# Moving the input statistics, their normalisation and v's product to other head steps of a cross-attention and expert kernel

**Profile.** How to read it: one execution, slowest core, us unless ns; L and a number is a source line. 1 busy time by engine, 2 the same in 40 slices (tenths; PEclk the granted TensorE clock), 3 DMA queues, 4 the chain that set the end, 5 groups by cost and what they waited for, 6 DMA issues and landing times. The chain is left out here.

```text
span 1283.6 us, 34888 instructions
## 1 busy us (share of the span) xinstructions
PE 1237.6 (96%) x10458; PEld 1021.7 (80%) x10458; DVE 769.3 (60%) x2413; ACT 673.0 (52%) x1573; POOL 674.1 (53%) x1039
## 2 busy tenths in 40 slices
PE   7899999999999999999999998999999999999997
PEld 6667777777777777777777666999999999999996
DVE  3668989989899898998989886112112112111111
ACT  4367677676776767677676662332322323323322
POOL 5346676676766667666676635333433433434322
PEclk9999999999999999999999999999999999999999
DMA  7356565665656656566664547999999999999992
GB/s 192 100 146 179 142 176 154 176 175 148 176 152 169 174 159 170 160 165 165 165 177 133 143 142 239 263 311 311 321 329 337 336 331 327 326 321 327 319 298 54
DMA packets 402902, 275.58 MB, mean 215 GB/s; under 512 B 25952, under 2 KB 388192, under 8 KB 402848
## 3 DMA queue, kind: packets, MB, share of 16 engines
q1 hardware_dynamic: 390560, 256.01, 70.4%
q0 software_dynamic: 12288, 18.88, 6.5%
HBM read 221.88 MB, written 52.43 MB: 214 GB/s over the span
## 5 line engine op out<-in xcount | busy, mean ns | idle before, releaser
L960 DVE TENSOR_REDUCE mx<-sm_ps 128x2 f32<-128x512 f32 x512 | 340.1, 682 | 38.2 <-PE sm_ps L498 35.1
L832 ACT ACTIVATE prob<-st_ps 128x512 f32<-128x512 f32 x512 | 296.5, 595 | 51.8 <-PE st_ps L508 44.0
L1365 POOL DMA_INDIRECT out<-prob,idx x64 | 101.9, 1592 | 250.4 <-DVE prob L1169 209.4
L498 PE MATMUL sm_ps<-k_stack,q_stack 96*128 96x256 bf16 x1024 | 198.7, 275 | 13.8 <-DVE mx L960 9.7
L508 PE MATMUL st_ps<-q_stack,k_stack 98*128 98x256 bf16 x1024 | 196.1, 273 | 1.9 <-DVE mx L960 0.6
L899 ACT ACTIVATE prob<-st_ps,b1c 128x128 f32<-128x128 f32 x256 | 73.1, 368 | 159.1 <-PE st_ps L740 159.1
L899 ACT ACTIVATE prob<-sm_ps,b1c 128x128 f32<-128x128 f32 x256 | 73.0, 369 | 157.4 <-PE sm_ps L740 157.4
L521 PE MATMUL av_ps<-prob,v_ones 128*32 128x256 f32 x2048 | 137.6, 386 | 0.0
L498 PEld LDWEIGHTS sm_ps<-k_stack,q_stack 96*128 96x128 bf16 x1024 | 80.5, 98 | 68.8 <-DVE mx L960 29.0
L1153 DVE TENSOR_SCALAR pick<-picks 128x128 fp32r (+1 forms) x64 | 14.5, 227 | 195.4 <-PE wd_ps L754 97.7
L740 PEld LDWEIGHTS sm_ps<-prob,w1r 128*128 128x128 f32 x1024 | 119.3, 192 | 2.4 <-DVE prob L1151 0.8
(11 more groups left out here) (195 smaller groups left out, 2264.1 us busy)
## 6 DMA issues: line engine op xcount, KB each, us to landing
w1r<-in_L_ffn_w SPq DMA_DIRECT2D x64, 1024.0 KB, 7.1
w2r<-in_L_ffn_w SPq DMA_DIRECT2D x128, 512.0 KB, 5.7
q_dram<-q_parts SPq DMA_DIRECT2D x32, 384.0 KB, 2.8
k_dram<-k_parts SPq DMA_DIRECT2D x32, 384.0 KB, 3.2
q_stack<-q_dram SPq DMA_DIRECT2D x64, 192.0 KB, 3.3
k_stack<-k_dram SPq DMA_DIRECT2D x64, 192.0 KB, 3.3
rows_dram<-rows SPq DMA_DIRECT2D x32, 320.0 KB, 2.5
xb<-in_x SPq DMA_DIRECT2D x32, 256.0 KB, 3.6
```

Of the source, the lines that this page charges most:

```text
L498: last = mm(sm_ps[h % 2][:, t], q_stack[p][0:ROWS, h, t * P:(t + 1) * P], k_stack[p][0:ROWS, h, :], start=True, stop=True)
L832: nc.scalar.activation(prob[quad % 2][:, s % 4], st_ps[s % 2][:], ACT.Exp, scale=float(HD) ** -0.5).then_inc(prob_s, 1)
L960: v.tensor_reduce(mx[b1_.parity][:, :, s], sm_ps[s % 2][:], AX.X, ALU.max).then_inc(mx_s, 1)
L1365: g.indirect_dma_start(out_rows[:, :], bass.IndirectOffsetOnAxis(ap=idx[r][:], axis=0), y[r % YS], None, compute_op=ALU.add).then_inc(y_ou ...
```

**Starting point.**

| | us |
|---|---|
| median of 3 runs (1278.53 to 1281.86) | 1280.18 |
| profiled execution | 1285.92 |
| its span | 1283.6 |
| TensorE matmul busy | 1237.6 (96%) |
| TensorE weight load busy | 1021.7 (80%) |
| VectorE busy | 769.3 (60%) |
| ScalarE busy | 673.0 (52%) |
| GpSimd busy | 674.1 (53%) |
| VectorE busy from 130 to 700 us | 515.57 of 570 |

**Task.**

```python
# x: (32, 256, 256) float32, ctx_768: (32, 256, 192) float32
def _L0_xattn_ref(x, cond, q_w, q_b, kv_w, kv_b, proj_w, proj_b):   # 16 heads of 16
    q = (x @ q_w + q_b).reshape(B, N, H, hd).transpose(0, 2, 1, 3)
    kv = (cond @ kv_w + kv_b).reshape(B, condN, 2, H, hd)
    k = kv[:, :, 0].transpose(0, 2, 1, 3)
    v = kv[:, :, 1].transpose(0, 2, 1, 3)
    attn = jax.nn.softmax(jnp.einsum('bhnd,bhmd->bhnm', q * scale, k), axis=-1)
    out = jnp.einsum('bhnm,bhmd->bhnd', attn, v).transpose(0, 2, 1, 3).reshape(B, N, C)
    return out @ proj_w + proj_b
...
x = x + _L0_xattn_ref(_layernorm(x), ctx_768, ...)
x = x + _L0_ffn_ref(_layernorm(x), ...)   # 64 experts of 256 -> 1024 -> 256, top 3, 128 slots each
```

**Patch.** The statistics of the input of a batch were made on VectorE in steps 7 and 8 of the iteration before the batch's own. They are now made in step 14 of the iteration before that. The normalisation on GpSimd moves from step 12 to step 5 of the iteration before the batch's own. The first two batches keep the old places. The product that makes v, with its copy on ScalarE, moves from step 11 to step 12.

```diff
--- before.py
+++ after.py
@@ -90,6 +90,11 @@
 
 
 NONE = Batch(-5, 0)
+
+
+def starts(b):
+
+    return isinstance(b.n, int) and b.n < 2
 
 
 def wait(engine, semaphore, value):
@@ -607,7 +612,7 @@
                         project(wk, c_parts[b0.parity], k_p, K_PASSES, k_bank(b0))
                         if b0.first:
                             warm(24)
-                    if s == 11 and b1_.valid:
+                    if s == 12 and b1_.valid:
                         wait(pe, neg2_s, b1_.n * 2 + 1)
                         for t in range(NT):
                             last = product(wa_ps[:, t], c_parts[b1_.parity], wv, slice(t * P, (t + 1) * P), slice(0, D), V_PASSES)
@@ -920,6 +925,7 @@
                 b0, b1_, b2_, b3, b4 = (batch(pair, odd, lag) for lag in range(5))
                 if part == "front":
                     nxt, b1_, b2_, b3, b4 = (NONE,) * 5
+                nx2 = NONE if part == "front" else batch(pair, odd, -2)
                 fresh = b0.valid and part != "back"
 
                 def neg_second(b, hf):
@@ -939,6 +945,18 @@
                     for half in range(2):
                         v.scalar_tensor_tensor(left[:, half, :], bank[:, half], bias[:, half:half + 1],
                                                parts[:, order[0], half, :], ALU.add, ALU.subtract).then_inc(done, 1)
+
+                def input_stats(b):
+
+                    wait(dve, x_in[b.parity], (b.half + 1) * DMA)
+                    wait(dve, mv1_s, b.n * NT)
+                    for t in range(NT):
+                        v.bn_stats(stats1[:, t, :], xb[b.parity][:, t, :]).then_inc(stats1_s, 1)
+                    wait(dve, ln1_s, b.n * 3)
+                    wait(dve, stats1_s, b.n * NT + NT)
+                    settle(dve)
+                    for t in range(NT):
+                        v.bn_aggr(mv1[:, t, :], stats1[:, t, :]).then_inc(mv1_s, 1)
 
                 def nearest_free(r):
 
@@ -1009,17 +1027,10 @@
                         v.reciprocal(zrec[:], zsum[:]).then_inc(zrec_s, 1)
                     if s == 7 and fresh:
                         rest(k1_s, kb, k_parts, K_ORDER, kr_s, qp_s, 0 if b0.first else b0.n * 2 + 2, k_bank(b0), k_left(b0))
-                    if s == 7 and nxt.valid:
-                        wait(dve, x_in[nxt.parity], (nxt.half + 1) * DMA)
-                        wait(dve, mv1_s, nxt.n * NT)
-                        for t in range(NT):
-                            v.bn_stats(stats1[:, t, :], xb[nxt.parity][:, t, :]).then_inc(stats1_s, 1)
-                    if s == 8 and nxt.valid:
-                        wait(dve, ln1_s, nxt.n * 3)
-                        wait(dve, stats1_s, nxt.n * NT + NT)
-                        settle(dve)
-                        for t in range(NT):
-                            v.bn_aggr(mv1[:, t, :], stats1[:, t, :]).then_inc(mv1_s, 1)
+                    if s == 7 and nxt.valid and starts(nxt):
+                        input_stats(nxt)
+                    if s == 14 and nx2.valid and not starts(nx2):
+                        input_stats(nx2)
                     if s == 8 and b3.valid:
                         wait(dve, proj_p, b3.n + 1)
                         wait(dve, xrb_s, b3.n + 1)
@@ -1253,6 +1264,9 @@
                         wait(pool, xr_in[b3.parity], (b3.half + 1) * DMA)
                         g.tensor_tensor(xr[b3.parity][:], xr[b3.parity][:],
                                         pb[:].unsqueeze(1).to_broadcast([P, NT, D]), ALU.add).then_inc(xrb_s, 1)
+                    if s == 5 and nxt.valid and not starts(nxt):
+                        wait(pool, xT_p, nxt.n)
+                        norm(nxt, mv1, rstd1, xb[nxt.parity], lambda t: xn[:, t, :], mv1_s, ln1_s, xn_s)
                     if s == 6 and b0.valid:
                         split(q_parts, Q_ORDER, qr_s, q_out, qp_s)
                     if s == 7 and last:
@@ -1295,7 +1309,7 @@
                     if s == 10 and b3.valid:
                         wait(pool, rows_out[b3.parity], b3.half * DMA)
                         norm(b3, mv2, rstd2, x1, lambda t: rows[b3.parity][:, t, 0:D], mv2_s, ln2_s, rx_s)
-                    if s == 12 and nxt.valid:
+                    if s == 12 and nxt.valid and starts(nxt):
                         wait(pool, xT_p, nxt.n)
                         norm(nxt, mv1, rstd1, xb[nxt.parity], lambda t: xn[:, t, :], mv1_s, ln1_s, xn_s)
                     if s == 13 and b4.valid and not last:
```

**Outcome.** About level: a run takes 0.26% more time than it did.

The changed kernel takes 1282.8 us (median of 12 runs, 1281.01 to 1286.31) against 1278.95 us for the kernel before (12 runs, 1276.66 to 1285.05): a ratio of 1.0026, 95% interval 1.0014 to 1.0038. It is slower by a quarter of a per cent: 0.0026 of the time is 3.3 us, the medians lie 3.9 us apart. The prediction said 1276 us.

The account below looks back on a forecast made before the run. In the attention stretch neither TensorE nor VectorE has much room, scores waiting for row maxima. Terms -0.28 + 0.3 - 0.2, about -0.15 us a batch, give -4 us over some 28 batches: 1276 us, range 1262 to 1290.

Parts of the forecast that it names:

- -0.15 us a batch over 28 full batches: Attention stretch: -0.28 for input transposes, +0.3 for v's product, -0.2 for head 13's scores; -4 us in all.
- 0.28 us a batch for the wait of the input transposes: TensorE's transposes of the normalised input wait 0.28 us a batch for GpSimd; normalising earlier was to remove this.
- The hole behind head 11: Before head 12's scores, with v's product behind them, TensorE idles from about 411.0 to 411.3; loses about 0.3 us.
- not 0.98: Statistics leaving VectorE's dense steps 7 and 8 free 0.98 us a batch; head 10's maximum ends near 411.3, not 412.3.
- the +0.1 us of the forecast's sum: Around v's product: +0.3 us lost by the hole, about 0.2 given back as head 13's scores no longer wait.
- a change within 0.3%: Whole kernel: time within 0.3% of the kernel before, chance 0.25; faster by over 0.3% had 0.43, slower 0.32.
- The strongest way to slower: Loop: VectorE saves only part, hole before head 12 grows to 0.7 us, last maxima slip; +0.4 us a batch, 1291 us.

**Why the prediction was wrong.**

**The outcome.** The changed kernel is slower by 0.26% (interval 0.14% to 0.38%), 1282.8 us against 1278.95. The main cause lies in the unrolled start; the loop itself came out even, at 22.45 us a batch against 22.48. In the start the moved statistics of one batch delay a copy on VectorE, TensorE is idle for 2.2 us instead of 1.1, and its granted clock then falls from 1.00 to 0.50 for 6.8 us. From the last scores ahead of this gap to the next batch's transposes the kernel takes 3.35 us longer than before, 1.1 of them idle time and the rest mostly the clock. With nothing changed but 18 matmuls on zeros that fill TensorE's idle time, the half clock from 53 to 60 us was gone and the same stretch took 2.3 us less; the kernel took 1281.58 us. With all three parts of the change left out of the start it took 1281.36 us. These are 1.2 and 1.4 us less than the changed kernel's 1282.8, or 0.32% and 0.39% (4.1 and 5.0 us) less by the ratios to the kernel before on the same chip, 0.9994 and 0.9987. The ratios flatter the two: on that chip the kernel before took 1283.22 us, though pieces of equal code took as long there as elsewhere. The fall of the clock at this place showed in all four profiled kernels that had the statistics moved in the start and TensorE unfilled, and in none of the six profiled executions that had them in the old place.

**The step that failed: the start was taken as nothing.** The forecast summed -0.15 us a batch over 28 full batches and had no term for the first iterations. In the profile of the kernel after, batch 7's transposes came 6.7 us later than in an execution of the kernel before with the rhythm of its timed ones (173.29 against 166.56 us): 1.3 us by a spell of half clock near 40 us, 3.4 at the place above, and 2.0 between the transposes of batch 2 and batch 7. TensorE's time at half clock there is 17.0 against 10.2 us. By the Trainium skill ("TensorE: Matmul & The Clock Gate", Terms), the penalty of a low clock is its time multiplied by the share of the clock that is missing, here half. By that rule the 6.8 us more would cost 3.4 us; the trace shows less, 2.3 us at this place, where TensorE is idle for a part of that time. In the timed executions the mean granted clock is 0.9922 in the changed kernel (12 executions), 0.9937 to 0.9941 in the kernel before (59 on three chips) and 0.9942 with the filling. Multiplied by 1281 us, the difference to the kernel before is some 2 us, an estimate of what the clock took of the 3.3 to 3.9 us.

**The step that was mis-sized: 0.28 us a batch for the wait of the input transposes.** The first profile of the kernel before showed that wait, and the change did remove it. But that execution (1285.9 us) was slower than every one of 12 timed ones. Profiled again, the same kernel waited next to nothing there (2.0 us in 24 batches at the weight loads instead of 6.8) and its loop ran at 22.48 us a batch instead of 22.74. So most of the gain was credited against a wait that those 12 runs, by their times, hardly have. Against the slow rhythm the changed loop, at 22.45 us, gives 0.29 us a batch; against the other one 0.03 us, less than 1 us for the loop.

**The hole behind head 11 was right in kind.** The forecast said that v's product had filled TensorE's wait for head 10's maximum, and that behind head 12's scores it leaves a hole of 0.3 us. The hole was 0.75 us: head 11's scores themselves had waited for VectorE and came 0.3 us earlier (4.06 instead of 4.35 us after the start of the output projection), and the maximum came 0.90 us earlier, not 0.98. As head 13's scores no longer waited, they still began only 0.14 us later than before on that scale, near the +0.1 us of the forecast's sum. v's move alone, without the statistics', cost 0.9 us a batch and took the kernel to 1.0186 of the kernel before.

**Why VectorE's relief bought nothing even without v's move.** With the statistics moved and v left in step 11 the loop fell only to 22.38 us, and head 0's scores began to wait for the load of k, 7.7 us in all. The forecast had no such bound. From head 0's scores over k's product, its split, its store and its load to the next head 0 are 22.4 us. With GpSimd's operation on k cut from 1.16 to 0.19 us (the third part of k left out) that loop fell to 21.61 us and the kernel from 1282.16 to 1261.62 us. The same cut left the loop of the kernel before at 22.59 us and that of the changed kernel at 22.41 us. With the cut in place, then, the moved statistics are worth 0.98 us a batch (22.59 to 21.61), all that they took from VectorE's dense steps, and v's move costs 0.80 of it (21.61 to 22.41). So two ways lie within 0.1 us of each other: in the changed kernel the one over head 10's maximum and v's product is the longest, with v in its old place the one over k's store and load.

**The range and the side.** The measured 1282.8 us lie inside the forecast's range of 1262 to 1290, on the other side of the kernel before than its 1276; a change within 0.3% had been given 0.25. The strongest way to slower that the forecast named, a growing hole in the loop, did occur but was paid for by VectorE's relief; its price, 1291 us, lay outside the forecast's own range. The loss came from a place that it hadn't looked at. That the number came within 7 us is owed to the smallness of the change and not to the account.

**What stays open.** A second spell of half clock near 40 us, after an idle time of 2.1 us that all eleven profiled executions have, appeared in three of them, all of kernels with the changed start or v's move; how often it comes in the timed executions isn't known. The 2.0 us between the transposes of batch 2 and batch 7 remained with the idle time filled and with the three parts left out of the start (114.30 and 114.14 us instead of 112.27), without more half clock. In the latter kernel the aggregates of the statistics still come a step earlier than in the kernel before, which in one iteration put VectorE back by 0.22 us; the rest has no cause shown.

**What to carry to other kernels.**

Before a wait is credited to a change, see that the profiled execution's time lies among the timed ones; if it doesn't, its rhythm may not be the usual one. When ratios from several chips are set side by side, see that the kernel in the denominator takes the same time on each; here it differed by 0.3%, as much as the effect. When work in a software pipeline moves to an earlier iteration, read the unrolled start by itself: work put ahead of a once-only step can open a gap on TensorE whose price is not only the gap (1.1 us here) but also the clock afterwards (some 2.2 us). And when two parts of a change each shift a loop, look for the round trip next behind the one that is shortened; here freeing 0.98 us a batch on VectorE bought 0.1 us, and the whole 0.98 once k's way through memory was shortened too.

**What the runs showed of the hardware.**

- An idle time of 2.2 us on TensorE came with a fall of the granted clock from 1.00 to 0.50, within the gap or up to 1.2 us behind it, in each of four kernels, and one of 1.1 us at the same place in none of six executions. The idle time of 2.1 us near 37 us was followed by a fall in three of eleven executions. So the length of the idle time alone doesn't decide it. The Trainium skill ("TensorE: Matmul & The Clock Gate", Part 1) says that the number of slow matmuls at a kernel's start varies from run to run with the phase of the gate. That a fall in the middle of a kernel varies too is what these traces show.
- A GpSimd operation on 128x2 elements took 1.01 us instead of 0.19 while VectorE ran an operation of 0.95 us with two inputs in SBUF. The Trainium skill ("SBUF — State Buffer", Who interferes with whom) says that a VectorE instruction with two SBUF inputs contends with a GpSimd instruction that reads SBUF; the trace agrees. I hadn't expected that on which of several small operations it falls sets a rhythm that lasts: 22.74 or 22.48 us a batch through one whole execution, 7.6 us in the span. With GpSimd's operation on k cut in the same kernel, both occurred within one execution, batches of 22.5 and 22.75 us in turn.
